# Grouped 1x1 convolution with GELU: the last four loads go out on ACT's queue beside the stores

## What was changed

SP issues the 12 first loads and then all 16 stores in order. The four remaining loads move to ACT's instruction stream and its queue: after the activations of tiles 8, 9, 10 and 11, ACT waits until the store of tile 0, 1, 2 or 3 has landed and issues load 12, 13, 14 or 15 into that slot.

```diff
-EMPTIED = 8
-REFILLED = TILES - SLOTS
+REFILL_AFTER = 8
...
             for t in range(SLOTS):
                 load(t)
-            for t in range(EMPTIED):
-                store(t)
-            for t in range(SLOTS, SLOTS + REFILLED):
-                sp.wait_ge(tile_stored[t - SLOTS], DMA)
-                load(t)
-            for t in range(EMPTIED, TILES):
+            for t in range(TILES):
                 store(t)
             for t in range(TILES):
                 sp.wait_ge(tile_stored[t], DMA)
...
                     nc.scalar.activation(cells(t, k * CHUNK, CHUNK), cells(t, k * CHUNK, CHUNK),
                                          GELU).then_inc(gelu_ready, 1)
+                u = t + SLOTS - REFILL_AFTER
+                if SLOTS <= u < TILES:
+                    act.wait_ge(tile_stored[u - SLOTS], DMA)
+                    act.dma_start(slots[:, u % SLOTS, :], x[u]).then_inc(tile_loaded[u], DMA)
```

## The program it belongs to

```python
xr = jnp.transpose(x, (0, 2, 3, 1)).reshape(B, H, W, 4, 128)
out = jnp.einsum('bhwij,ijk->bhwik', xr, wc)
out = out.reshape(B, H, W, C).transpose(0, 3, 1, 2)
return jax.nn.gelu(x + out, approximate=False)
```

## The kernel as it stood

| what | value |
|---|---|
| time, median of 3 runs | 206.14 us (205.63 to 206.25) |
| the profiled execution's own time | 206.58 us |
| its span, slowest core / all cores | 205.3 us / 202.6 to 205.3 us |
| PE, DVE, ACT busy | 137.6, 78.4, 68.8 us |
| mean granted clock of the slowest core | 0.748 |
| SP's queue (q1) | 67.11 MB, 96.3% of 16 engines' span |
| rate over the span | 327 GB/s |

### One profiled run, no edit

One profiled execution on the slowest core, in us unless ns is written; L12 is line 12 of the kernel. 1 busy time (PEld: TensorE's weight loads), 2 busy tenths in 40 slices (PEclk: granted clock), 3 DMA queues, 4 the chain that ended last, 5 costly groups with the idle time before them and its releaser, 6 DMA issues.

```text
span 205.3 us, 966 instructions; the slowest of 8 cores (202.6 to 205.3 us)
## 1 busy us (share of the span) xinstructions
PE 137.6 (67%) x256; PEld 57.8 (28%) x256; DVE 78.4 (38%) x64; ACT 68.8 (34%) x65; POOL 0.2 (0%) x4
## 2 busy tenths in 40 slices
PE   0069999999999999999999100009999999000000
PEld 0034444444444444444443000004444443000000
DVE  0007564656556564656556200002456555200000
ACT  0006545455454545455454300000454554300000
POOL 0000000000000000000000000000000000000000
PEclk9999888888888888888888755555788888755555
DMA  4999999999999999999999999999999999999992
GB/s 143 283 308 303 364 319 329 351 342 332 338 351 345 311 350 405 377 358 351 361 345 351 361 275 220 342 316 313 303 284 431 370 358 348 348 338 361 348 377 89
DMA packets 4756, 67.23 MB, mean 327 GB/s; under 512 B 528, under 2 KB 656, under 8 KB 656
## 3 DMA queue, kind: packets, MB, share of 16 engines
q1 hardware_dynamic: 4608, 67.11, 96.3%
q10 hardware_dynamic: 144, 0.07, 0.2%
HBM read 33.62 MB, written 33.55 MB: 327 GB/s over the span
## 4 chain that ended last, share of the span: by engine, by line
PE 67%; another core or an unknown queue 12%; DMA 5%; DVE 1%; ACT 1%; issue 0%; DVEq 0%; ACTq 0%
PE products L95 67%; DMA weights<-wc 5%; DVE slots L107 1%; ACT slots L117 1%; DVEq L106 0%; ACTq L116 0%
## 5 line engine op out<-in xcount | busy, mean ns | idle before, releaser
L95 PE MATMUL products<-slots,weights 128*128 128x512 f32 x256 | 137.6, 711 | 37.3 <-DMA slots<-x 25.2
L107 DVE TENSOR_TENSOR slots<-products,slots 128x1024 f32<-128x1024 f32 x64 | 78.4, 1225 | 97.9 <-PE products L95 97.9
L117 ACT ACTIVATE slots<-slots 128x1024 f32<-128x1024 f32 x64 | 67.5, 1057 | 91.7 <-DVE slots L107 91.5
L95 PEld LDWEIGHTS products<-slots,weights 128*128 128x128 f32 x256 | 57.8, 227 | 116.1 <-issue 116.1
L117 ACT ACT_TABLE_LOAD x1 | 1.3, 1283 | 16.9 <-DVE slots L107 16.9
L35 POOL MEMSET const-uint8-127<- 128x1 uint8 x1 | 0.1, 102 | 0.0
L35 POOL MEMSET const-bfloat16-1.0<- 128x1 bf16 x1 | 0.1, 101 | 0.0
L35 POOL MEMSET const-float32-0.0<- 128x1 f32 x1 | 0.1, 99 | 0.5 <-issue 0.5
L35 POOL MEMSET const-float32-1.0<- 128x1 f32 x1 | 0.1, 98 | 0.0
## 6 DMA issues: line engine op xcount, KB each, us to landing
slots<-x SPq DMA_DIRECT2D x16, 2048.0 KB, 51.4
out<-slots SPq DMA_DIRECT2D x16, 2048.0 KB, 55.5
weights<-wc ACTq DMA_DIRECT2D x1, 64.0 KB, 10.8
```

What stands on the lines that cost most here:

```text
L95: last = nc.tensor.matmul(products[:, n % PSUM_SLOTS, bank:bank + BANK], weights[:, :], cells(t, k * CHUNK + bank, BANK), start=True, stop ...
L107: nc.vector.tensor_tensor(cells(t, k * CHUNK, CHUNK), products[:, n % PSUM_SLOTS, :], cells(t, k * CHUNK, CHUNK), ADD).then_inc(sum_ready, 1)
L117: nc.scalar.activation(cells(t, k * CHUNK, CHUNK), cells(t, k * CHUNK, CHUNK), GELU).then_inc(gelu_ready, 1)
```

## A guess before measuring

It took the kernel as bound by its transfers end to end. With gains of 5.3 us at the mixed rate or 1.6 us from the dip alone, and some cost for turns, it took 2.1 off 206.1: 204.0 us, range 199.5 to 208.5.

## Timing with the edit

The kernel now needs 0.54% more time.

The changed kernel took 207.1 us (median of 19 runs, 206.08 to 209.4) against 205.89 us (19 runs, 205.08 to 206.68). The ratio is 1.0054, with a 95% interval of 1.0038 to 1.0070. Two of its 19 runs, at 209.4 and 207.48 us, were disturbed and are left out of the ratio. The prediction of 204.0 us, faster, lies on the wrong side; the measured time is inside its range of 199.5 to 208.5 us.

A forecast was written before the change was run, and what follows sets the result against it.

The forecast's parts named there:

- The forecast gain of 2.1 us: Whole kernel: 2.1 us off 206.1, from a faster rate, allowing some cost for reads and writes in turns.
- That the kernel is bound by transfers, and that TensorE's earlier end is worth nothing: Whole kernel: DMA share 1.00 or 1.01 in the windows cited; ending TensorE's long idle time is off the path.
- That the dip at the turn from stores to loads would go: At the turn from stores to refills, the 206 GB/s dip disappears, gaining about 1.6 us.
- its small case, 1.6 us: From 116 to 156 us: refills keep their late rate near 314 GB/s and only the dip of 206 goes.
- That loads beside stores run at 349 GB/s, the mean of 336 for loads and 363 for stores: The 116 to 156 us stretch, at 303 GB/s, would run at 349 beside stores, 5.3 us less.
- The sum: 12.1 MB from 116 to 156 us, moved beside stores at 349 GB/s, need 34.7 us, 5.3 less.
- The rival that the forecast named: Interleaved reads and writes for some 50 us: 6 per cent less rate costs 3 us, 208.0 us; slower's chance 0.32.
- That moving an issue removes or adds nothing by itself: Refill issues: the queues never run dry in either version, so moving an issue removes nothing; only the rate can change.
- That ACT's waits are no danger: ACT's waits before refills: store 0 lands around 82 us, tile 12 at some 101, before TensorE finishes tile 11 at 113.5.

## Review

### Why the prediction was wrong

**The main cause.** The forecast gain of 2.1 us was to come from loads beside stores moving at 349 GB/s, and they moved at 336: over the whole stretch that the change reorders, a core carried 26.93 MB against 27.03 MB before, so the gain was nothing. What was added is a term outside the cores' spans that comes with the transfers on ACT's queue. On a chip where both were timed together, the changed kernel was 0.64 us slower than the one before (208.06 against 207.41 us, means). Of that, 0.37 us lie outside the spans (1.66 against 1.29 us, ranges that don't touch); the 0.27 us in the longest span are not clear of noise (-0.11 to 0.66 us). On the first chip the undisturbed runs differ by 1.1 us, of which by the same reading 0.39 us (1.67 against the 1.28 of one profiled execution) are outside and about 0.7 inside. Where these 0.7 us come from stays open: the two profiled executions don't show them (mean spans 203.9 us before, 203.5 changed).

**That the kernel is bound by transfers, and that TensorE's earlier end is worth nothing: right.** The DMA engines were full throughout in both kernels. TensorE ended at 156.0 instead of 174.95 us on core 0, and the kernel was no faster for it.

**That the dip at the turn from stores to loads would go: wrong.** The forecast took even its small case, 1.6 us, from this. The dip did not go, it moved: the mean of the eight cores was 273 GB/s from 116 to 126 us before, and 280 from 86 to 96 us in the changed kernel (272 on another chip). It appeared in every kernel of this case where loads began amid stores, on either queue. With only the last refill moved to ACT's queue, core 0 showed two dips, 247 and 252, instead of one, and the kernel took 208.23 us against 207.25, of which 0.25 us lie outside the spans. The hump where loads end is there in both as well (384 before, 375 after).

**That loads beside stores run at 349 GB/s, the mean of 336 for loads and 363 for stores: wrong, and this is the step that failed.** From 96 to 146 us, with both kinds under way, the changed kernel moved 336 GB/s, and 322 to 329 in the middle of it (308 to 330 on another chip). Both terms of the mean were too high for that place. The 336 is that of the early loads, while the refills, which are what the change moves, ran at 314 to 318 before. The 363 holds the hump of 400 from 76 to 86 us; behind it stores ran at 354. The mean of 316 and 354 is 335, and that is what was measured. The sum had a second fault: it took the 12.1 MB of the stretch from 116 to 156 us at the higher rate but did not charge the stores beside them, which come down from 363 to 349. That is 1.3 us for as many bytes, so the forecast's own figures give 4.0 us and not 5.3. The 2.1 us that it settled on were not worked out from either case.

The rival that the forecast named, 6 per cent less from reads and writes in turns and 208.0 us, came nearer in time (207.1), but in part by luck: it counted on the dip's return, which did not come, and did not know of the term outside the spans.

**What mixing costs is shown by one wait, against loads kept apart, and not against the kernel before.** With the refills on ACT's queue, issued together at about 124 us, and SP's later stores held until the third refill had landed, the longest span was 204.80 us. With that one wait taken out, so that stores went on beside the refills, it was 206.14 us: 1.34 us for the same transfers on the same queues (0.93 to 1.78 us by resampling the runs). The kernel before had 206.12 us there. So the form with two queues and loads apart held a gain inside the spans, 1.32 us, which unbroken stores give back, and mixing left no loss against one queue. Why loads apart on two queues beat the kernel before was not isolated.

**That moving an issue removes or adds nothing by itself: wrong by 0.37 us.** Every kernel that gave ACT's queue transfers beyond the weights had more time outside the spans: 1.65 us with four of the first loads there, 1.66 to 1.67 for the change, 1.78 to 1.80 with the refills issued together and stores held back, 1.68 with the stores let go on, 1.53 with four transfers of 16 KB, 1.54 with one refill; it was 1.28 or 1.29 us for the kernel before on three chips, and 1.29 for one that mixed loads and stores on SP's queue alone. What the term is made of stays open. The forecast read only the span and never asked what else the time holds, although the page before had it: 206.58 us for a span of 205.3.

**That ACT's waits are no danger: right in effect.** On core 0 ACT stood 4.73 us before it could issue load 15, since store 3 lands later when the queues are shared; it is off the path, since the transfers were never short of work.

**The rule on several issuers, and the figure for a core's rate.** The Trainium skill, page "DMA: Bandwidth & Descriptors", section "Issuing engines are not separate DMA queues", says that transfers of either issuer run on the same 16 engines and interleave, and that several issuers save only issue time. The trace agrees that the engines were full either way and that the two queues shared them. It does not agree that only issue time can change: the spans were 1.32 us shorter with the refills apart on ACT's queue, and 0.37 us came on outside them; here the measurement decides. The page "HBM Reference" of the Trainium skill, section "Specifications (TRN2)", gives about 358 GB/s a core when both cores of a pair stream. Stores alone agree, at 350 to 356; early loads, at 340, refills alone, at 314 to 318, and both kinds together, at 336, stay below it.

### What to carry to other kernels

Where transfers bound the whole kernel, price a new order of transfers by the rate that each kind has alone in the place it moves from, without the humps and dips of the turns, and charge both kinds for the mixture. Here the mean of late refills (316) and steady stores (354) gives 335, and the mixture had 336; in the kernel whose refills all went out at 124 us it had 323 from 136 to 176 us, where refills alone (302) and stores give 328. Count a dip for each turn from stores to loads as well, and don't expect it to go when the turn is moved. Read the profiled execution's own time beside its span, too: a term of 0.4 us can sit between them and follow the choice of queue.

### What the runs showed of the hardware that was not expected

- The time outside the longest span varied by 0.05 to 0.2 us within a kernel and rose from 1.28 us to between 1.53 and 1.80 us as soon as ACT's queue carried more than the weights.
- Stores alone moved 350 to 356 GB/s as a mean of the cores, early loads 340 (332 on another chip), refills alone after stores 302 to 318, and both together mostly 312 to 353 by windows of 10 us (308 at the lowest). At each turn from stores to loads the rate fell to between 252 and 293 for a window of 10 us, and where loads gave way to stores it rose, in all but the kernel that alternated them in one queue, to 374 to 401.
- With refills on ACT's queue and stores on SP's, each queue got about half of the bytes: 162 to 176 and 159 to 173 GB/s from 96 to 136 us.
- Four extra transfers of 16 KB, 0.06 MB in rows of 128 bytes, lengthened the mean span by 1.54 us; 0.06 MB at 350 GB/s would be 0.2 us. No run isolated why.
- Two queues gave 1.32 and 1.94 us inside the spans, on two chips, when loads and stores were kept apart but for about a tile at either edge.
